# Splitting each node tile's projection into two halves with rounds of ranks between them

### What is the reference?

```python
def reference(x, src, dst, edge_attr_5, node_type_19, ...):
    K = typed_linear(x, Wk, bk, node_type)      # x @ W[type] + b[type]
    Q = typed_linear(x, Wq, bq, node_type)
    V = typed_linear(x, Wv, bv, node_type)
    e0, e1, e2 = (time_emb(edge_attr[:, c], w_time, b_time) for c in range(3))
    att, v = edge_msgs(K[row], Q[col], V[row], e1, e2)
    att_i, v_i = edge_msgs(K[col], Q[row], V[col], e2, e1)
    att = seg_softmax(att, col, n)              # over the edges of one node
    att_i = seg_softmax(att_i, row, n)
    agg = segment_sum(cat(v * att, e0), col) + segment_sum(cat(v_i * att_i, e0), row)
    o = typed_linear(cat(agg, agg), Wa, ba, node_type)
    return layernorm(x + layernorm(o + x) * gamma[node_type] + beta[node_type])
```

### What does the change do?

The two matmuls by chunks of 128 features, which stood one behind the other, stand apart, and the three rounds of a tile are dealt out as one behind the turn, one between the two chunks, and one behind the second chunk. Every matmul, operand and semaphore is as before; the semaphore that tells that the tile is projected is still raised by the second chunk.

```diff
@@ -564,7 +564,7 @@
                     for g in range(4):
                         i = 4 * it + g
                         h = g % 2
-                        cut = [many * g // 4, many * (2 * g + 1) // 8, many * (g + 1) // 4]
+                        cut = [many * (3 * g + c) // 12 for c in range(4)]
                         pe.wait_ge(x_in[g], 16 * it + 16)
                         wait(pe, turned_sb, i - 1)
                         for c in range(KC):
@@ -577,11 +577,12 @@
                         wait(pe, nrow_ready, i - 1)
                         nc.tensor.matmul(nrow_ps[h][:, 0:ROWT], ones_b[0:3, :], bias[h][:],
                                          start=True, stop=False)
-                        for c in range(KC):
-                            mm = nc.tensor.matmul(nrow_ps[h][:, 0:ROWT], xT[h][:, c, :], w[h][:, c, :],
-                                                  start=False, stop=(c == KC - 1))
-                        mm.then_inc(projected, 1)
+                        nc.tensor.matmul(nrow_ps[h][:, 0:ROWT], xT[h][:, 0, :], w[h][:, 0, :],
+                                         start=False, stop=False)
                         rounds(it, cut[1], cut[2])
+                        nc.tensor.matmul(nrow_ps[h][:, 0:ROWT], xT[h][:, 1, :], w[h][:, 1, :],
+                                         start=False, stop=True).then_inc(projected, 1)
+                        rounds(it, cut[2], cut[3])
```

### What did one profiled run look like?

How to read it: one execution, slowest core, us unless ns; L and a number is a source line. 1 busy time by engine, 2 the same in 40 slices (tenths; PEclk the granted TensorE clock), 3 DMA queues, 4 the chain that set the end, 5 groups by cost and what they waited for, 6 DMA issues and landing times. The chain is left out here.

```text
span 5288.9 us, 133236 instructions
## 1 busy us (share of the span) xinstructions
PE 3759.7 (71%) x32600; PEld 2231.0 (42%) x32601; DVE 4161.4 (79%) x13296; ACT 2255.7 (43%) x4671; POOL 2957.6 (56%) x4304
## 2 busy tenths in 40 slices
PE   1357775777777777777877787787677777777276
PEld 1223333444444444444444444444444444444133
DVE  5667775888888888888888888888677777777677
ACT  1001113666666666666666666665122222222033
POOL 4522224777777777777777777777333333333444
PEclk9589997888888888888888888888899999999555
DMA  7643336444444444444444444443444444444454
GB/s 146 193 119 116 111 98 181 146 146 145 144 143 144 142 143 141 143 141 139 142 141 138 137 138 134 138 101 94 118 121 123 121 120 123 121 114 113 125 158 128
DMA packets 494872, 705.14 MB, mean 133 GB/s; under 512 B 154517, under 2 KB 410746, under 8 KB 494689
## 3 DMA queue, kind: packets, MB, share of 16 engines
q0 software_dynamic: 127232, 390.85, 25.4%
q1 hardware_dynamic: 362626, 308.64, 20.9%
q10 hardware_dynamic: 4956, 5.01, 0.3%
HBM read 510.06 MB, written 234.01 MB: 141 GB/s over the span
## 5 line engine op out<-in xcount | busy, mean ns | idle before, releaser
L1171 POOL DMA_INDIRECT back_rows<-rowb x976 | 1024.7, 1050 | 464.8 <-issue 333.9
L1161 POOL DMA_INDIRECT kvr<-node_rows,rowb x976 | 1074.9, 1101 | 337.7 <-issue 275.1
L1224 PE MATMUL e_ps<-table,hot_t 128*128 x1952 | 953.9, 593 | 267.0 <-ACT rowb L1327 206.4
L1327 ACT COPY rowb<-e_ps 128x446 f32<-128x446 f32 x976 | 493.0, 533 | 893.7 <-PE e_ps L1224 893.5
L1183 POOL COPY acc<-accq 128x57 f32 x976 | 263.7, 270 | 785.0 <-DVE accq L1506 665.4
L1247 PEld LDWEIGHTS tp_ps<-less_ident,tops 128*128 128x128 f32 x3904 | 506.9, 194 | 420.5 <-DVE tops L1469 305.2
L1234 PE MATMUL st_ps<-ident,masked 128*128 128x128 f32 x1952 | 376.8, 324 | 407.6 <-DVE masked L1407 398.2
L1239 PE MATMUL tp_ps<-masked,ident 128*128 128x512 f32 x976 | 642.0, 747 | 0.0
L1502 DVE SCALAR_TENSOR_TENSOR accq<-accq,keepf,av_ps 128x57 f32<-128x57 f32 x1952 | 507.4, 260 | 161.0 <-ACT keepf L1314 79.4
L1247 PE MATMUL tp_ps<-less_ident,tops 128*128 128x128 f32 x3904 | 544.6, 283 | 103.0 <-DVE tops L1469 103.0
L1460 DVE TENSOR_REDUCE tmax<-st_ps 128x4 f32<-128x512 f32 x488 | 337.6, 692 | 310.7 <-PE st_ps L1234 308.3
(11 more groups left out here) (268 smaller groups left out, 7320.4 us busy)
## 6 DMA issues: line engine op xcount, KB each, us to landing
rowb<-back_rows SPq DMA_DIRECT2D x976, 132.5 KB
acc_slots<-accq SPq DMA_DIRECT2D x244, 178.0 KB, 2.7
w<-weights_all SPq DMA_DIRECT2D x68, 479.0 KB
rT<-etime SPq DMA_DIRECT2D x976, 3.5 KB
kvr<-node_rows,rowb POOLq DMA_INDIRECT x976
back_rows<-rowb POOLq DMA_INDIRECT x976
table<-node_rows SPq DMA_DIRECT2D x2, 5463.5 KB, 29.9
w_both<-in_L_gnn_Wa_dram SPq DMA_DIRECT2D x19, 512.0 KB, 4.0
```

The source lines that it names most:

```text
L1161: nc.gpsimd.indirect_dma_start(kvr[j][:, tile, 0:ROWT], None, node_rows, bass.IndirectOffsetOnAxis(rowb[j][:, tile, ROWB - 1:ROWB].bitcast ...
L1171: nc.gpsimd.indirect_dma_start(back_rows, bass.IndirectOffsetOnAxis(rowb[j][:, tile, ROWB:ROWB + 1].bitcast(I32), 0), rowb[j][:, tile, VOF ...
L1224: nc.tensor.matmul(e_ps[tile % 2][:, 0:2 * PART], hot_t[j][:, tile, :], table[:, at(blocks[tile]), :].rearrange("p o k -> p (o k)"), start ...
L1327: nc.scalar.copy(rowb[j][:, tile, 0:ROWK].rearrange("p (c k) -> p c k", c=2)[:, :, 0:PART], e_ps[tile % 2][:, 0:2 * PART].rearrange("p (c ...
```

### What were the times without the change?

| | |
|---|---|
| median of three runs | 5293.18 us (5287.95 to 5302.68) |
| the profiled execution's own time | 5290.95 us |
| its span | 5288.9 us |
| its mean granted TensorE clock | 0.863 |
| the loop: first and last reduction on VectorE begin | 296.5 and 793.2 us |
| 490 to 590 us, within the loop: TensorE, VectorE, ScalarE, GpSimd busy | 74.31, 77.37, 12.66, 26.93 us |
| granted TensorE clock in 290-390, 390-490, 490-590, 590-690, 690-795 us | 0.94, 0.95, 0.95, 0.97, 0.90 |

### What was expected?

The prediction took VectorE, idle only when TensorE comes late, to bound the loop. Saving 0.86 us for 68 tiles gave 58 us at most, 43 with a second stall; taking 50 gave 5243 us, between 5225 and 5270.

### What happened to the run time?

The edit saved 1.4% of the run time.

The changed kernel took 5217.63 us (median of four runs, 5216.8 to 5222.54) against 5295.99 us before (four runs, the three above and one of 5298.8 us): a ratio of 0.9857, 95% interval 0.9841 to 0.9872, so about 78 us or 1.4% faster. The profiled executions, 5290.95 and 5216.8 us, stand 74 us apart.

What follows compares the result with a forecast made beforehand.

Steps and rivals of the forecast that it cites:

- What bounds the loop: Loop from 296 to 794 us: VectorE sets the pace, idle 129.8 us in 69 waits on TensorE's rank matmuls.
- The wait of one tile: VectorE's wait behind a tile's projection: two of four passes, some 0.86 us, leave it; 1.38 falls to about 0.5 us.
- The second half costs nothing: Projection's last two passes, behind the next round, run about 511.6 to 512.5 while VectorE is busy: little or no cost.
- The term for the clock: TensorE's clock held low through the loop: waits about 2 us, adding 40 us, 5333 us; slower given 0.03.
- The finer mixture: Projection halves set between rounds in the loop; if they held TensorE's clock low, 40 us more; slower given 0.03.
- The 50 us for the shorter wait: Loop saving over 68 tiles: 58 us at most, 43 us if the second half stalled VectorE, 50 taken.

### Why the prediction had the wait right and the clock wrong

**The main cause of the outcome.** VectorE sets the pace of this loop and loses time almost only while TensorE is busy with a node tile's projection. Splitting the projection cut that wait from 1.38 to 0.56 us in an ordinary tile, and it kept TensorE's clock up, which had fallen to 1.2 GHz eleven times in the loop and now fell once. The loop of 200 rounds went from 496.7 to 426.0 us. The two parts were measured apart: with the projection left whole and short extra matmuls put into TensorE's idle time, the loop took 475.9 us with the clock at 1.00 behind its first tile. So the clock is worth about 21 us and the shorter wait about 50 us of the 70.7; the other 3.5 us between the two profiled executions lie outside the loop.

**What bounds the loop: right.** The prediction said that VectorE's waits on the rank matmuls were the only time to win. Within the loop they fell by 69.5 us, from 102.5 to 33.0, and the loop by 70.7.

**The wait of one tile: right.** Two of four passes, 0.86 us, were to leave the gap, and the wait to fall from 1.38 to about 0.5 us. It fell to 0.56 us.

**The second half costs nothing: right, for the reason given.** The round ahead of it runs back to back (its four matmuls start 0.17 us apart), so the half starts as VectorE takes up that round, and is over before VectorE has built the next operands. With the second half moved one round later, behind an ordinary round, one for whose operands TensorE has to wait, it cost 0.29 us a tile; the first half's wait then fell from 0.56 to 0.21 us, and the whole took 5227.64 us, 10 us more by the medians. So the piece that follows an ordinary round pays, and the piece behind the next round pays less.

**The term for the clock: wrong, and the step that failed.** The sum gave each tile the saving of one tile at full clock, 43 to 58 us in all, 50 taken; that part came to 49.9 us. It put the gain from the clock at nothing, as if the clock were the same before and after, and named it only as a danger on the slow side. The runs showed 20.8 us there, most of the 25 us between the forecast of 5243 us and the measured 5217.63 us. The finer mixture, feared to hold the clock low, kept it up. Yet a row that stood in front of the prediction, a wait of 2.97 us, showed that some tiles of the kernel before ran at the lower level of 1.2 GHz, and such a tile has more to give. There were twelve such waits, 38.0 us together, where 1.38 us each would have made 16.6. After the change no wait is over 2 us. The mean of 1.88 us for one wait against 1.38 us in the tile that was read ought to have led there, though it was itself misread: the sum of 129.8 us holds one wait of 27.35 us ahead of the loop, and the mean within it is 102.5 / 68 = 1.51 us.

**The 50 us for the shorter wait: hit partly by luck.** The figure stood between 58 us, which is 0.86 us in each of 68 tiles, and 43 us, for a second half that costs something. The second half cost nothing, but the tiles were not alike: the first of each pass of four had a wait of only about 0.55 us to lose, the other three lost 0.80 to 0.90 us, and the four tiles of the last pass kept 4.8 of their 4.9 us. At full clock a pass saved 3.08 us, which is 0.77 us a tile and not 0.86.

**Why the clock stayed up.** In the kernel before, each of the eleven falls came within 0.9 us of the start of a projection, a little before it or a little after, when TensorE had just waited several times for VectorE's operands ahead of a rank matmul, up to 0.92 us at a time. With these idle times filled (77.3 us of them left in place of 119.3) and the projection whole, the clock stayed up. With the projection in halves the waits are 64.1 us and one fall is left; with VectorE then slowed by 0.18 us per pair they are 99.6 us, and six falls came, the clock at 0.97 to 0.98. So the falls go with the idle time between rounds and not with the length of the projection, and the change shortened the idle time by making VectorE wait less. The Trainium skill, page "TensorE: Matmul & The Clock Gate", section "A second HAM failure mode: psum-queue depth-cycling", describes a kernel whose TensorE idles briefly between groups of matmuls, often enough that its clock swings between the two levels. The trace agrees: the waits ended by VectorE's operands came 229 times between 300 and 790 us, 119.3 us in all, the longest 1.0 us, and the clock swung between 1.00 and 0.50.

**What stays open.** The medians stand 78 us apart and the profiled executions 74; no trace shows where the other 4 us come from. And with the projection whole, two rounds ahead of it and one behind, the kernel took 5341.11 us, 43 us more than before: the clock was 0.84, 0.86 and 0.95 in three stretches of 100 us, and 32 waits were over 2 us. That shows how much such falls cost, not why this order brings more of them: TensorE's waits for VectorE's operands took the same share of that loop (131 of 548 us, against 119 of 497), so their sum alone does not tell how often the clock falls.

### What carries over to other kernels?

When one engine serves a pacing engine and does a second job besides, cut the second job into pieces, and try each behind a unit of the first job that was already late: here that unit ran back to back, and the piece behind it was hidden. Before summing one tile's saving over a loop, list all its waits and not their mean: the outliers (here twelve of 68) may run at another clock, some tiles (here the first of each pass) have less to lose, and the wait ahead of the loop is no part of it. A change that lets TensorE wait less can pay twice, so its clock belongs into the sum on both sides, and a few filler matmuls in the idle time tell what that part is worth.

### What did the runs show of the hardware?

TensorE's granted clock fell to 1.2 GHz in a loop where it was never idle for long: the longest wait for an operand was 1.0 us. Two extra matmuls of 196 columns behind the pairs of rank matmuls, except those directly ahead of a turn or a projection, held it at 1.00 from 390 to 690 us and made the kernel 27 us faster while it did more. Moving one round from behind the projection to ahead of it, with the same instructions, took the clock from 0.95 to 0.84 in one stretch of 100 us and made the kernel 0.84% slower.
